# A two-layer gated cross-attention and mixture-of-experts kernel on one core: the preamble's work in another order

## The chip, the cores and the metric

The kernel runs on one core of a Trainium2 chip, in one launch. The metric is the device time in microseconds; the time before is the median of three runs, 305.04 us (304.7 to 305.37).

## What is computed

Two batches of 512 tokens of width 128 (`x`) and two contexts of 77 tokens pass through two layers, in float32. Each layer adds a gated cross-attention and then a gated feed-forward part (FFN) to `x`, each on a layer norm of it:

```
x = x + tanh(g_xattn[l]) * attention_l(layernorm(x), ctx)
x = x + tanh(g_ffn[l])   * ffn_l(layernorm(x))
# layer 0 attention, 16 heads of 8
q = softmax_head(x Wq.T + bq);  k = softmax_head(ctx Wk.T + bk);  v = ctx Wv.T + bv
out = (q + (q kv) / sum(q * sum_n k)) Wp.T + bp          with kv = k.T v for each head
# layer 0 FFN: 8 experts, the two best are weighted, all eight are computed
out = sum_e w[t,e] * (gelu(x W1[e] + b1[e]) W2[e] + b2[e])
# layer 1 attention: head h sees each STRIDE[h]-th key only, strides 1, 2, 4, 8 in turn; softmax(q k / sqrt 8) v
# layer 1 FFN: one shared and 8 routed experts, silu(gate) * up, down
```

## The kernel before

The program gives each engine its own list of instructions, written out by hand, and ties the lists together with semaphores. In the FFN loops a table, `PACE`, says at which loop index `u` an engine takes up a step of the attention of the other batch; each engine reads the same table, and an engine executes strictly in its own order.

**Preamble.** All that precedes the first expert: SP (SyncE) issues the loads, constants first, then the tokens `X` of batch 0 and four weight matrices, the tokens of batch 1 and four weights more, then the experts' weights in a ring of three buffers (`a_in`, `b_in`); a load into a used buffer waits until the pair before it has been split (`conv0`). The bias rows are loaded twice into two partitions; VectorE (DVE) makes of them, in `split_bias` (lines 1053 to 1062, three instructions for each half of the fields), one row rounded to `float32r` and one with the rest, so that a single matmul of two partitions adds a bias (`bias`, line 394). DVE then does the layer norm of batch 0 (`layer_stats`, `normalise`; the reciprocal root is GpSimd's `power`, line 304), the softmax of the context's keys, and the queries' softmax (`q_sub`, `q_norm`). TensorE transposes weights, context and tokens and makes keys, values and queries. `output(0)` closes the attention of batch 0, `resid(0)` adds it to `X`, and a second layer norm, a transpose (`turn_r`), the router's `logits` and ScalarE's `evac_r` lead to the first expert matmul, `up(0)`.

Two things for layer 1 are also made in the preamble. `Kb` (line 1091) are the keys of both batches, masked for each head, eight DVE instructions; `Vb` are the values picked for each stride by five matmuls (`vsel`, line 593) and masked by ten DVE instructions (`split_heads`, line 1108), and a column of ones (line 1122).

**FFN of layer 0.** For each batch 32 units `u` (8 experts, 4 chunks of 128 hidden columns). `up(u)` is three `float32r` matmuls (high times high, high times low, low times high; lines 390 to 392), ScalarE takes the gelu of the result, DVE the rounding and the rest (`hhi`, `hlo`, lines 1141 and 1143), and `down(u)` is three more. TensorE runs `up(u+2)` ahead of `down(u-1)`. GpSimd splits the expert weights (`rest0`, line 309) after ScalarE's `high0`, and adds the weighted expert results into `accT`. Between the first units stand `turn_w(0)`, `spread(0)` and `b2_sum(0)`, which bring the routing weights into place. During the first 32 units the attention of batch 1 is interleaved, during the second 32 layer 1's attention of batch 0.

**Layer 1** follows in the same manner.

Of the kernel before, what the change touches and what calls it, by code (L numbers as in the profile page):

```python
# [35 lines left out]
for _name, _w in (("ident", P), ("ones", P), ("heads", P), ("hmask", H), ("rank", NE), ("power", TB), ("parts", 2),  # L36
                  ("pick", SCORES), ("vmask", SCH * VW), ("spread", NE * P)):
    AT[_name] = _n
    _n += _w
# [18 lines left out]
def constants():  # L58
# [17 lines left out]
    a[0:2, AT["parts"]:AT["parts"] + 2] = [[0, -1], [1, 1]]  # L76
    for e in range(NE):
        for r in (e, NE + e):
# [10 lines left out]
            evac_q=14.5, output=16, resid=17, norm_r=18.5, turn_r=20, evac_r=22.5, logits=24, low=24, route=26,  # L89
            weights=28.5, r_exp=29.5, turn_w=29.5, evac_w=30, b2=31, acc_init=31.5),  # L90
    2: dict(back=3, resid_b=3, power_x=4, norm_x=6.5, turn_x=8, evac_x=8, qt=9, evac_qt=10, scores_0=10.5,
# [33 lines left out]
def build(nc, const, x, ctx, attn_w, cols, rows, tail_row, router_w, b2_twice, w1, w2, gate_up_w, down_w, out):  # L125
    with ExitStack() as stack:
# [23 lines left out]
        biasr = sb("biasr", [2, 6 * C], F32R)  # L150
        onesr = sb("onesr", [2, P], F32R)
# [20 lines left out]
        ks = sb("ks", [S, B * C])  # L172
        vs = sb("vs", [S, B * C])
# [7 lines left out]
        bias_raw, bias_rest = [d[0:2, 0:6 * C] for d in sdbuf]  # L181
# [5 lines left out]
        Kb = sb("Kb", [P, B, SCORES])  # L187
        V1 = sb("V1", [S, B * C])
# [3 lines left out]
        PT = [sb(f"PT{i}", [P, SCH * P]) for i in range(2)]  # L192
        orec = sb("orec", [P, 2 * TB, H])
# [28 lines left out]
        names = """const_in const2_in const3_in x0_in x1_in ctx_in raw0_in raw1_in vec_in row_in tail_in bias_part bias_set small_in spread_set  # L222
# [42 lines left out]
        def _(sp):  # L265
            sp.dma_start(cst[:, 0:EARLY], const[:, 0:EARLY]).then_inc(s["const_in"], 16)
            for i in range(2):
                sp.dma_start(X[:, i, :, :], x[i].rearrange("(p t) c -> p t c", t=TB)).then_inc(s[f"x{i}_in"], 16)
                sp.dma_start(wraw[:, 4 * i:4 * i + 4, :], attn_w[4 * i:4 * i + 4].rearrange("w p c -> p w c"))\
                  .then_inc(s[f"raw{i}_in"], 16)  # L270
                if i == 0:
                    sp.dma_start(vrows[:, :], cols).then_inc(s["vec_in"], 16)
                    sp.dma_start(trow[:, :], tail_row).then_inc(s["tail_in"], 16)
            for i in range(NE + NE + 1):
                if i == 1:
                    sp.dma_start(wr_sb[:, :, :], router_w.rearrange("p (l e) -> p l e", l=2)).then_inc(s["small_in"], 16)
# [25 lines left out]
        def _(pool):  # L302
# [34 lines left out]

            pool.wait_ge(s["const_in"], 16)
# [44 lines left out]
        def _(pe):  # L383
# [10 lines left out]
            def bias(dst, field, repeat):  # L394

                rhs = biasr[:, field * C:(field + 1) * C].unsqueeze(1).to_broadcast([2, repeat, C])
                return pe.matmul(dst, onesr[:, 0:dst.shape[0]], rhs, start=True, stop=False, skip_group_check=True)
# [6 lines left out]

            pe.wait_ge(s["const_in"], 16)
            pe.wait_ge(s["ctx_in"], 16)
            for b in range(B):
                turn(bank[2][:, b * S:(b + 1) * S], ctx_sb[:, b, :], S).then_inc(s["cx_ps"], 1)
# [66 lines left out]
            def turn_w(k):  # L475
                pe.wait_ge(s["w_done"], k + 1)
                pe.wait_ge(s["split_hi"], k + 1)
                for t in range(TB):
                    last = turn(bank[7 if k < 2 else 6][0:2 * NE, t * P:(t + 1) * P], wsplit[:, t, :, :].bitcast(F32).rearrange("p r e -> p (r e)"))
                last.then_inc(s["wT_ps"], 1)  # L480

            def b2_sum(k):

                pe.wait_ge(s["wT_done"], k + 1)
                pe.matmul(bank[4][:, :], b2x2[:, :], wT[:, k, :].bitcast(F32), start=True, stop=True).then_inc(s["b2_ps"], 1)
# [10 lines left out]
            def scores(k, i):  # L496
# [3 lines left out]
                if n == 0:  # L500
                    pe.wait_ge(s["kb_done"], 1)
# [41 lines left out]
            own.update(turn_o=turn_o, output=output, turn_r=turn_r, logits=logits, turn_w=turn_w, b2=b2_sum)  # L543


            turn_weights(0, bank[0])
            pe.wait_ge(s["cx_done"], 1)
            pe.wait_ge(s["wt_done"], 1)
            pe.wait_ge(s["bias_set"], 1)
            kv = bank[3][0:S, :]  # L550
            pe.matmul(kv, onesr[:, 0:S], biasr[:, BK0 * C:(BK0 + 2) * C].rearrange("p (m c) -> p m c", c=C)
                      .unsqueeze(2).to_broadcast([2, 2, B, C]), start=True, stop=False, skip_group_check=True)
# [8 lines left out]
            turn_x(0)  # L561
            queries(0)
# [14 lines left out]
            pe.wait_ge(s["bias_set"], 2)  # L577
# [7 lines left out]
            last.then_inc(s["k1_ps"], 1)  # L585
            turn_q(0)
            output(0)

            pe.wait_ge(s["const2_in"], 16)
            pe.wait_ge(s["k1_done"], 2)  # L590
            for m in range(SCH):
                w = min(P, SCORES - m * P)
                pe.matmul(bank[1 + m // 2][0:w, m % 2 * B * C:(m % 2 + 1) * B * C],
                          K("pick", SCORES)[0:S, m * P:m * P + w], V1[:, :], start=True, stop=True).then_inc(s["vsel_ps"], 1)
            turn_r(0)
            logits(0)


            def up(u):
# [6 lines left out]
                if u == 1:  # L606
                    pe.wait_ge(s["vsel_read"], 2)
# [5 lines left out]
            def spread(j):  # L613

                if j < 2:
                    pe.wait_ge(s["vsel_read"], min(4 + 2 * j, SCH))
                else:
                    pe.wait_ge(s["mult_done"], j - 1)
                pe.wait_ge(s["wT_done"], j // NE + 1)
                pe.matmul(bank[2 + j % 2][:, :], spreadr[:, j % NE * P:(j % NE + 1) * P], wT[:, j // NE, :],  # L620
                          start=True, stop=True).then_inc(s["wb_ps"], 1)

            def down(u):
                j, c = u // CH0, u % CH0
                pe.wait_ge(s["lo_done"], u + 1)
                if c == 0:
# [6 lines left out]
            for u in range(2 * U0):  # L633
                if u == 0:
                    turn_w(0)
                if u == 1:
# [87 lines left out]
        def _(act):  # L724

            act.dma_start(ctx_sb[:, :, :], ctx.rearrange("b s c -> s b c")).then_inc(s["ctx_in"], 16)
            act.dma_start(bias_raw, rows).then_inc(s["row_in"], 16)
# [110 lines left out]
            def spread_in(j):  # L838
# [3 lines left out]
                act.copy(wb[j % 2][:, :], bank[2 + j % 2][:, :]).then_inc(s["wb_done"], 1)  # L842

            for u in range(2 * U0):
# [9 lines left out]
                act.activation(hf[u % NHF][:, :], bank[u % 2][:, :], ACT.Gelu, bias=bias).then_inc(s["gelu_done"], 1)  # L854
                if u % CH0 == 3 and u // CH0 + 1 < 2 * NE:
                    spread_in(u // CH0 + 1)
                if u == 0:
                    evac_w(0)
                if u == 1:
                    spread_in(0)  # L860
                    acc_init(0)
# [53 lines left out]
        def _(dve):  # L915
# [130 lines left out]

            own = dict(resid_b=resid_b, norm_x=lambda k: normalise(2 * k), q_sub=q_sub, q_norm=q_norm)
# [28 lines left out]
            split_bias(1)  # L1076
            dve.wait_ge(s["bias_set"], 2)
# [167 lines left out]
```

## Time and profile before

| What | Before |
|---|---|
| median of the runs | 305.04 us (304.7 to 305.37) |
| profiled execution, span from first to last instruction | 301.9 us |
| profiled execution's own time | its span; no device time of that one execution is given beside it, and the median of the runs is 3.1 us above the span |
| TensorE (PE) busy | 266.4 us (88%) |
| VectorE (DVE) busy | 220.0 us (73%) |
| ScalarE (ACT) busy | 176.0 us (58%) |
| GpSimd (POOL) busy | 119.9 us (40%) |
| chain that ended last | PE 59%, DVE 26%, ACT 6%, issue 5% |

TensorE's busy time is modelled and covers matmuls that wait in its pipe, so 88% is not 88% of its peak. The granted clock is that of TensorE, 1.00 being 2.4 GHz and 0.50 being 1.2 GHz.

### The profile page before, as it was taken

Reading aid. Unit: us, or ns where it says so; the run is one execution under the profiler, and the core shown is the slowest. Engines: PE = TensorE matmul, PEld = TensorE weight load, DVE = VectorE, ACT = ScalarE, POOL = GpSimd, SP = SyncE. Lnnn points to the kernel's source line nnn. Section 1 sums busy time; section 2 is a strip of 40 time slices with the busy share of each in tenths; the row PEclk is TensorE's granted clock in tenths of the full one; section 3 lists DMA queues with packets and bytes.
Section 4 is the critical chain, followed back from the end, with each engine's and each line's share of the span. In section 5 each row is a group of like instructions: output and inputs, shape, how many; then the busy total and the mean of one; then the engine's idle time right before and its main releaser. Section 6 shows DMA issues by size and latency. Waiting matters only on the chain.

```text
span 301.9 us, 3690 instructions
## 1 busy us (share of the span) xinstructions
PE 266.4 (88%) x1145; PEld 195.1 (65%) x1145; DVE 220.0 (73%) x478; ACT 176.0 (58%) x304; POOL 119.9 (40%) x104
## 2 busy tenths in 40 slices
PE   2968679958999989989899979969799999999994
PEld 1757456726777756757678747636578776777782
DVE  3599794799689777999696798659644766575643
ACT  3327346864747587764976745723856565566552
POOL 0227570435132102554343481748134533556440
PEclk9999855997999999999999997999999999999999
DMA  7822430011000000031012010000000000010001
GB/s 218 271 69 72 140 107 15 0 53 54 0 0 0 3 0 0 0 104 54 2 53 54 0 52 0 2 0 0 2 0 2 0 0 2 0 35 2 2 0 35
DMA packets 11774, 10.60 MB, mean 35 GB/s; under 512 B 907, under 2 KB 9177, under 8 KB 11755
## 3 DMA queue, kind: packets, MB, share of 16 engines
q1 hardware_dynamic: 11586, 10.29, 11.4%
q8 instruction: 9, 0.15, 0.2%
q10 hardware_dynamic: 169, 0.09, 0.1%
q14 instruction: 10, 0.08, 0.1%
HBM read 9.85 MB, written 0.52 MB: 34 GB/s over the span
## 4 chain that ended last, share of the span: by engine, by line
PE 59%; DVE 26%; ACT 6%; issue 5%; POOL 2%; DMA 1%; SPq 0%; DVEq 0%; ACTq 0%
PE bank L390 14%; PE bank L392 12%; PE bank L391 12%; PE bank L386 5%; DVE hlo L1143 4%; DVE xn L937 3%; PE bank L529 3%; DVE Kb L1091 2%; PE bank L505 2%; PE bank L678 2%; PE bank L620 2%; DVE hhi L1141 2%; DVE prodbuf L1133 2%; DVE stats L926 1%; ACT hf L854 1%
## 5 line engine op out<-in xcount | busy, mean ns | idle before, releaser
L1143 DVE TENSOR_TENSOR hlo<-hf,hhi 128x512 fp32r<-128x512 f32 x64 | 54.1, 858 | 11.0 <-ACT hf L854 9.9
L854 ACT ACTIVATE hf<-bank,vcols 128x512 f32<-128x512 f32 x64 | 43.4, 691 | 10.0 <-DVE hlo L1143 8.6
L390 PE MATMUL bank<-hhi,wd_hi 128*128 128x512 f32 x100 | 42.6, 426 | 6.2 <-DVE hlo L1143 5.6
L336 POOL TENSOR_TENSOR accT<-accT,prodbuf 128x512 f32<-128x512 f32 x16 | 21.4, 1334 | 60.7 <-DVE prodbuf L1133 60.5
L1161 DVE TENSOR_TENSOR hf<-bank,prodbuf 128x512 f32<-128x512 f32 x36 | 24.8, 690 | 28.2 <-ACT prodbuf L881 28.1
L392 PE MATMUL bank<-hhi,wd_lo 128*128 128x512 f32 x100 | 39.7, 397 | 0.0
L391 PE MATMUL bank<-hlo,wd_hi 128*128 128x512 f32 x100 | 39.6, 396 | 0.0
L370 POOL TENSOR_TENSOR hlo<-hf,hhi 128x512 fp32r<-128x512 f32 x17 | 22.3, 1313 | 42.4 <-ACT hhi L887 42.4
L390 PE MATMUL bank<-xhi,wa_hi 128*128 128x512 f32 x72 | 33.9, 471 | 1.1 <-ACT hf L854 0.9
L392 PE MATMUL bank<-xhi,wa_lo 128*128 128x512 f32 x72 | 29.7, 412 | 0.0
L391 PE MATMUL bank<-xlo,wa_hi 128*128 128x512 f32 x72 | 29.6, 411 | 0.0
L881 ACT ACTIVATE prodbuf<-bank 128x512 f32<-128x512 f32 x36 | 21.5, 598 | 11.2 <-PE bank L392 9.7
L390 PE MATMUL bank<-xwhi,wa_hi 128*128 128x512 f32 x64 | 27.1, 424 | 0.6 <-DVE hf L1161 0.4
L390 PEld LDWEIGHTS bank<-hhi,wd_hi 128*128 128x128 f32 x100 | 19.5, 195 | 12.2 <-DVE hlo L1143 7.3
L851 ACT ACTIVATE hhi<-bank,vcols 128x512 fp32r<-128x512 f32 x32 | 22.1, 691 | 7.8 <-PE bank L392 7.8
L392 PE MATMUL bank<-xwhi,wa_lo 128*128 128x512 f32 x64 | 25.1, 392 | 0.0
L1141 DVE CAST hhi<-hf 128x512 fp32r<-128x512 f32 x32 | 20.0, 625 | 6.9 <-ACT hf L854 6.7
L391 PE MATMUL bank<-xwlo,wa_hi 128*128 128x512 f32 x64 | 25.0, 390 | 0.0
L361 POOL TENSOR_TENSOR xwlo<-wb,xwhi 128x512 fp32r<-128x512 f32 x16 | 20.7, 1297 | 10.0 <-ACT xwhi L873 10.0
L313 POOL TENSOR_TENSOR wa_lo<-a_in,wa_hi 128x512 fp32r<-128x512 f32 x8 | 11.6, 1453 | 32.5 <-ACT wd_hi L733 32.5
L887 ACT CAST hhi<-hf 128x512 fp32r<-128x512 f32 x36 | 22.1, 613 | 1.4 <-DVE hf L1161 1.4
L392 PEld LDWEIGHTS bank<-hhi,wd_lo 128*128 128x128 f32 x100 | 19.2, 192 | 4.4
(171 smaller groups left out, 532.9 us busy)
## 6 DMA issues: line engine op xcount, KB each, us to landing
a_in<-in_gate_up_w SPq DMA_DIRECT2D x9, 256.0 KB, 2.6
a_in<-in_w SPq DMA_DIRECT2D x8, 256.0 KB, 2.9
b_in<-in_w SPq DMA_DIRECT2D x8, 256.0 KB, 3.8
b_in<-in_down_w SPq DMA_DIRECT2D x9, 128.0 KB, 2.6
cst<-in_const SPq DMA_DIRECT2D x1, 652.0 KB, 6.7
X<-in_x SPq DMA_DIRECT2D x2, 256.0 KB, 3.8
accT<-in_attn_w SPq DMA_DIRECT2D x2, 256.0 KB, 4.2
out<-X SPq DMA_DIRECT2D x4, 128.0 KB, 1.8
```

Of the source, the lines that this page charges most:

```text
L336: pool.tensor_tensor(accT[:, b, :], accT[:, b, :], prod[j % 2][:, :], ALU.add).then_inc(s["accum_done"], 1)
L370: pool.tensor_tensor(hlo[v % NH][:, :], hf[v % NHF][:, :], hhi[v % NH][:, :].bitcast(F32), ALU.subtract)\
L390: pe.matmul(dst, w[0], x[0], start=start, stop=False, skip_group_check=True)
L391: pe.matmul(dst, w[0], x[1], start=False, stop=False, skip_group_check=True)
L392: return pe.matmul(dst, w[1], x[0], start=False, stop=stop, skip_group_check=True)
L851: act.activation(hhi[u % NH][:, :], bank[u % 2][:, :], ACT.Gelu, bias=bias)
L854: act.activation(hf[u % NHF][:, :], bank[u % 2][:, :], ACT.Gelu, bias=bias).then_inc(s["gelu_done"], 1)
L881: act.activation(sg[v % 2][:, :], bank[v % 2 * 2][:, :], ACT.Silu).then_inc(s["silu_done"], 1)
L887: act.copy(hhi[v % NH][:, :], hf[v % NHF][:, :]).then_inc(s["hmhi_done"], 1)
L1141: dve.tensor_copy(hhi[u % NH][:, :], hf[u % NHF][:, :]).then_inc(s["hi_done"], 1)
L1143: dve.tensor_tensor(hlo[u % NH][:, :], hf[u % NHF][:, :], hhi[u % NH][:, :].bitcast(F32), ALU.subtract)\
L1161: dve.tensor_tensor(hf[v % NHF][:, :], bank[v % 2 * 2 + 1][:, :], sg[v % 2][:, :], ALU.mult).then_inc(s["hm_done"], 1)
```

## The change

- SP loads the tokens of batch 0 ahead of the constants; the second four weights move ahead of the first expert's; the tokens of batch 1 move behind it; the large constant block for `vsel` moves behind the third expert's loads.
- The bias rows are loaded once, into one partition. ScalarE rounds them (`bhi`) ahead of its other work, GpSimd subtracts (`blo`) ahead of its first `power`, and `bias` is two matmuls of one partition. DVE's `split_bias` goes.
- TensorE gets filler matmuls (`warm`): 128x512, on a tile that DVE's first instruction sets, into bank 6.
- `Kb` of batch 0 is made by four DVE instructions at units 12 to 15 of the first FFN pass, that of batch 1 at units 0.5 to 2 of the second. `vsel` moves to unit 19, `split_heads` to units 20.5 to 23, the ones column (`vsum`) to 15.
- `turn_w(0)`, `spread(0)`, `b2_sum(0)` and their evacuations move from units 0 and 1 to units 2 and 3; `spread(0)` and `b2_sum` use other banks.

```diff
 PACE = {
+            kb_0=12, kb_1=13, kb_2=14, kb_3=15, vsum=15,
...
+            evac_q=14.5, output=16, resid=17, vsel=19, vsplit_0=20.5, vsplit_1=21, vsplit_2=21.5, vsplit_3=22, vsplit_4=23, norm_r=18.5, ...
...
+    2: dict(kb_0=0.5, kb_1=1, kb_2=1.5, kb_3=2, back=3, resid_b=3, ...
...
+            tokens(0)
+            sp.dma_start(cst[:, 0:EARLY], const[:, 0:EARLY]).then_inc(s["const_in"], 16)
+            weights(0)
+            sp.dma_start(vrows[:, :], cols).then_inc(s["vec_in"], 16)
+            sp.dma_start(trow[:, :], tail_row).then_inc(s["tail_in"], 16)
+            weights(1)
             for i in range(NE + NE + 1):
                 if i == 1:
+                    tokens(1)
...
+                if i == NRAW:
                     sp.dma_start(cst[:, EARLY:], const[:, EARLY:KEPT]).then_inc(s["const2_in"], 16)
...
+            pool.wait_ge(s["bias_hi"], 1)
+            pool.tensor_tensor(blo[:, :], brow, bhi[:, :].bitcast(F32), ALU.subtract).then_inc(s["bias_set"], 1)
             pool.wait_ge(s["const_in"], 16)
             power(0)
...
-                rhs = biasr[:, field * C:(field + 1) * C].unsqueeze(1).to_broadcast([2, repeat, C])
-                return pe.matmul(dst, onesr[:, 0:dst.shape[0]], rhs, start=True, ...)
+                for i, part in enumerate((bhi, blo)):
+                    rhs = part[:, field * C:(field + 1) * C].unsqueeze(1).to_broadcast([1, repeat, C])
+                    pe.matmul(dst, onesr[:, 0:dst.shape[0]], rhs, start=i == 0, ...)
+            def warm(n):
+                for _ in range(n):
+                    pe.matmul(bank[6][:, :], hhi[0][:, 0:P], hhi[0][:, :], start=True, stop=True)
...
+            def vsel(k):
+                pe.wait_ge(s["const2_in"], 16)
+                pe.wait_ge(s["x_done"], 2)
+                for m in range(SCH):
+                    w = min(P, SCORES - m * P)
+                    pe.matmul(bank[(6, 7, 4)[m // 2]][0:w, ...], K("pick", SCORES)[0:S, ...], V1[:, :], ...)
...
-                if n == 0:
-                    pe.wait_ge(s["kb_done"], 1)
+                if i == 0:
+                    pe.wait_ge(s["kb_done"], NC * (k - 1))
...
+            pe.wait_ge(s["warm_set"], 1)
+            warm(7)
...
+            warm(2)
             turn_weights(0, bank[0])
+            warm(2)
             (keys and values)
             turn_x(0)
+            warm(1)
             queries(0)
             (kcum, KVT, second weights, M2, K1, V1)
+            warm(6)
             turn_q(0)
             output(0)
...
-            for m in range(SCH):
...
+            warm(12)
             turn_r(0)
+            warm(1)
             logits(0)
             up(0)
             up(1)
             for u in range(2 * U0):
-                if u == 0:
+                if u == 2:
                     turn_w(0)
-                if u == 1:
+                if u == 3:
                     pe.wait_ge(s["spread_set"], 1)
                     spread(0)
                     b2_sum(0)
...
+            act.wait_ge(s["row_in"], 16)
+            act.copy(bhi[:, :], brow).then_inc(s["bias_hi"], 1)
...
+            def key_block(b, c):
+                n = KEYS[c]
+                if b + c == 0:
+                    dve.wait_ge(s["k1_done"], 2)
+                key = KT[:, b * S:(b + 1) * S][:, 0:S:STRIDE[c]].unsqueeze(1).to_broadcast([P, SLOTS, n])
+                dve.tensor_tensor(class_of(Kb[:, b, :], c, CLASS_AT[c]), key, wide(K("hmask", H)[...], n), ALU.mult)
+            own.update({f"kb_{c}": lambda k, c=c: key_block(k - 1, c) for c in range(NC)})
+            own.update({f"vsplit_{m}": lambda k, m=m: split_heads(m) for m in range(SCH)})
+            own.update(vsum=sum_columns)
+            dve.memset(hhi[0][:, :].bitcast(F32), 0.5).then_inc(s["warm_set"], 1)
             dve.wait_ge(s["x0_in"], 16)
-            dve.wait_ge(s["const_in"], 16)
-            dve.wait_ge(s["row_in"], 16)
-            split_bias(0)
             layer_stats(0)
+            dve.wait_ge(s["const_in"], 16)
             normalise(0)
...
-            split_bias(1)
-            dve.wait_ge(s["bias_set"], 2)
             q_sub(0)
...
-            dve.wait_ge(s["k1_done"], 2)
-            for b in range(B):
-                for c in range(NC):
...
             resid(0)
...
-            for m in range(3):
-                split_heads(m)
             route(0)
             weights(0)
-            for m in range(3, SCH):
-                split_heads(m)
...
```

## Rows read from the trace of the kernel before

**Rows 1.** Stretches: busy us and count of each engine, granted clock, DMA share, GB/s.

```profile
4.00:34.00 30.00, 23.69 (x89) 18.48 (x89) 24.48 (x52) 12.00 (x26) 12.34 (x10) 1.00 0.54 162
...
36.00:50.00 14.00, 11.31 (x31) 6.98 (x30) 10.55 (x39) 7.60 (x13) 6.36 (x5) 0.50 0.24 66
...
66.00:69.00 3.00, 0.00 (x0) 0.00 (x0) 2.96 (x3) 0.00 (x0) 3.00 (x3) 0.99 0.00 0
69.00:72.00 3.00, 2.72 (x6) 2.17 (x7) 2.97 (x5) 1.96 (x3) 1.36 (x1) 0.50 0.47 131
72.00:106.00 34.00, 34.00 (x156) 25.42 (x154) 27.65 (x54) 20.95 (x36) 7.87 (x6) 0.99 0.00 1
```

**Rows 2.** The chain that ended last: start, us, what.

```profile
14.19 1.31 DVE sd L1058
15.53 1.52 DVE biasr L1061
...
30.71 0.75 DVE X L945
...
33.06 1.02 POOL rstd L307
```

**Rows 3.** Timeline, VectorE up to the queries' softmax: start, us, instruction, [idle before].

```profile
4.54 0.35 DVE L1056 CAST biasr<-sd 2x384 fp32r<-2x384 f32 x1 [4.54 <-DMA X<-in_x]
...
5.90 0.85 DVE L926 BATCH_NORM_STATS2 stats<-X 128x6 f32<-128x128 f32 x4
...
8.58 1.12 DVE L937 TENSOR_SCALAR xn<-X,mv,rstd 128x128 f32<-128x128 f32 x4 [1.20 <-POOL rstd L307]
...
13.47 0.42 DVE L1075 TENSOR_TENSOR ks<-kd,kr 77x256 f32<-77x256 f32 x1
...
17.07 0.69 DVE L950 TENSOR_REDUCE qm<-bank 128x64 f32<-128x512 f32 x1
...
19.25 0.69 DVE L960 TENSOR_TENSOR sd<-sd,kcum 128x512 f32<-128x512 f32 x1
```

**Rows 4.** Timeline, TensorE: the same work in the preamble and in the FFN.

```profile
12.35 2.08 PE L429 MATMUL bank<-WT,xnT 128*128 128x128 f32 x8
...
23.63 1.11 PE L386 MATMUL bank<-cst,q 128*128 128x128 f32 x4 [1.21 <-DVE sd L967]
...
26.76 0.80 PE L453 MATMUL bank<-WT,q1T 128*128 128x128 f32 x2 [0.44 <-ACT q2T L753]
...
37.64 1.88 PE L471 MATMUL bank<-wr_sb,xnT 128*128 128x8 f32 x8
...
54.36 1.16 PE L429 MATMUL bank<-WT,xnT 128*128 128x128 f32 x8
...
83.73 0.49 PE L453 MATMUL bank<-WT,q1T 128*128 128x128 f32 x2
...
85.40 0.39 PE L454 MATMUL bank<-M,q2T 128*128 128x128 f32 x2
...
98.87 1.06 PE L471 MATMUL bank<-wr_sb,xnT 128*128 128x8 f32 x8
```

**Rows 5.** Timeline, the head of the FFN: `up(0)`, the first `hlo`, `up(5)`.

```profile
39.36 0.77 PE L390 MATMUL bank<-xhi,wa_hi 128*128 128x512 f32 x1
...
46.23 0.68 DVE L1143 TENSOR_TENSOR hlo<-hf,hhi 128x512 fp32r<-128x512 f32 x1
...
55.59 0.39 PE L391 MATMUL bank<-xlo,wa_hi 128*128 128x512 f32 x1
55.83 0.40 PE L392 MATMUL bank<-xhi,wa_lo 128*128 128x512 f32 x1
```

**Rows 6.** One line's instructions: duration ns min/median/max, first and last start, forms.

```profile
L1091 DVE TENSOR_TENSOR Kb<-KT,cst x8: 295/1248/1581, 23.5 to 29.5; 128x308 f32<-128x308 f32 x2, 128x156 f32<-128x156 f32 x2, 128x80 f32<-128x80 f32 x2, 128x40 f32<-128x40 f32 x2
L1108 DVE TENSOR_TENSOR Vb<-bank,cst x10: 277/281/284, 38.2 to 44.7; 128x128 f32<-128x128 f32 x8, 72x128 f32<-72x128 f32 x2
```

**Rows 7.** Costliest groups: busy, mean ns of one, idle before.

```profile
L313 POOL TENSOR_TENSOR wa_lo<-a_in,wa_hi 128x512 fp32r<-128x512 f32 x8 | 11.6, 1453 | 32.5 <-ACT wd_hi L733 32.5
```

More of the change, by code:

```diff
@@ L35 @@
 AT, _n = {}, 0
-for _name, _w in (("ident", P), ("ones", P), ("heads", P), ("hmask", H), ("rank", NE), ("power", TB), ("parts", 2),
+for _name, _w in (("ident", P), ("ones", P), ("heads", P), ("hmask", H), ("rank", NE), ("power", TB),
                   ("pick", SCORES), ("vmask", SCH * VW), ("spread", NE * P)):
@@ L88 @@
     1: dict(turn_x=1.5, evac_x=2, queries=3, q_sub=3.5, q_exp=6, q_norm=6.5, turn_q=11.5, power_r=13,
-            evac_q=14.5, output=16, resid=17, norm_r=18.5, turn_r=20, evac_r=22.5, logits=24, low=24, route=26,
+            kb_0=12, kb_1=13, kb_2=14, kb_3=15, vsum=15,
+            evac_q=14.5, output=16, resid=17, vsel=19, vsplit_0=20.5, vsplit_1=21, vsplit_2=21.5, vsplit_3=22, vsplit_4=23, norm_r=18.5, turn_r=20, evac_r=22.5, logits=24, low=24, route=26,
             weights=28.5, r_exp=29.5, turn_w=29.5, evac_w=30, b2=31, acc_init=31.5),
-    2: dict(back=3, resid_b=3, power_x=4, norm_x=6.5, turn_x=8, evac_x=8, qt=9, evac_qt=10, scores_0=10.5,
+    2: dict(kb_0=0.5, kb_1=1, kb_2=1.5, kb_3=2, back=3, resid_b=3, power_x=4, norm_x=6.5, turn_x=8, evac_x=8, qt=9, evac_qt=10, scores_0=10.5,
             scores_1=10.5, sub_0=11, sub_1=11.5, scores_2=11.5, sub_2=12, sub_3=12.5, scores_3=13, exp_0=14,
@@ L192, in build @@
         PT = [sb(f"PT{i}", [P, SCH * P]) for i in range(2)]
+        ks, vs = [PT[0][0:S, i * B * C:(i + 1) * B * C] for i in range(2)]
         orec = sb("orec", [P, 2 * TB, H])
@@ L457, in output @@
                 last.then_inc(s["y_ps"], 1)
+            def vsel(k):
[3 more added lines that the diff above has]
+                    w = min(P, SCORES - m * P)
+                    pe.matmul(bank[(6, 7, 4)[m // 2]][0:w, m % 2 * B * C:(m % 2 + 1) * B * C],
+                              K("pick", SCORES)[0:S, m * P:m * P + w], V1[:, :], start=True, stop=True).then_inc(s["vsel_ps"], 1)
             def turn_r(k):
@@ L484, in b2_sum @@
                 pe.wait_ge(s["wT_done"], k + 1)
-                pe.matmul(bank[4][:, :], b2x2[:, :], wT[:, k, :].bitcast(F32), start=True, stop=True).then_inc(s["b2_ps"], 1)
+                pe.matmul(bank[7][:, :], b2x2[:, :], wT[:, k, :].bitcast(F32), start=True, stop=True).then_inc(s["b2_ps"], 1)
             def back(k):
@@ L542, in _ @@
                 own[f"pv_{i}"] = lambda k, i=i: pv(k, i)
-            own.update(turn_o=turn_o, output=output, turn_r=turn_r, logits=logits, turn_w=turn_w, b2=b2_sum)
+            own.update(turn_o=turn_o, output=output, vsel=vsel, turn_r=turn_r, logits=logits, turn_w=turn_w, b2=b2_sum)
+            pe.wait_ge(s["warm_set"], 1)
+            warm(7)
+            pe.wait_ge(s["const_in"], 16)
+            pe.wait_ge(s["ctx_in"], 16)
+            for b in range(B):
+                turn(bank[2][:, b * S:(b + 1) * S], ctx_sb[:, b, :], S).then_inc(s["cx_ps"], 1)
+            warm(2)
             turn_weights(0, bank[0])
+            warm(2)
             pe.wait_ge(s["cx_done"], 1)
             pe.wait_ge(s["wt_done"], 1)
+            pe.wait_ge(s["bias_hi"], 2)
             pe.wait_ge(s["bias_set"], 1)
             kv = bank[3][0:S, :]
-            pe.matmul(kv, onesr[:, 0:S], biasr[:, BK0 * C:(BK0 + 2) * C].rearrange("p (m c) -> p m c", c=C)
-                      .unsqueeze(2).to_broadcast([2, 2, B, C]), start=True, stop=False, skip_group_check=True)
+            for i, part in enumerate((bhi, blo)):
+                pe.matmul(kv, onesr[:, 0:S], part[:, BK0 * C:(BK0 + 2) * C].rearrange("p (m c) -> p m c", c=C)
+                          .unsqueeze(2).to_broadcast([1, 2, B, C]), start=i == 0, stop=False, skip_group_check=True)
             for m in (1, 2):
@@ L625, in down @@
                 pe.wait_ge(s["lo_done"], u + 1)
-                if c == 0:
+                if c == 0 and j > 0:
                     pe.wait_ge(s["wb_done"], j + 1)
@@ L1084, in _ @@
             q_norm(0)
-            dve.wait_ge(s["k1_done"], 2)
-            for b in range(B):
-                for c in range(NC):
-                    n = KEYS[c]
-                    key = KT[:, b * S:(b + 1) * S][:, 0:S:STRIDE[c]].unsqueeze(1).to_broadcast([P, SLOTS, n])
-                    last = dve.tensor_tensor(class_of(Kb[:, b, :], c, CLASS_AT[c]), key,
-                                             wide(K("hmask", H)[:, c * SLOTS:(c + 1) * SLOTS], n), ALU.mult)
-            last.then_inc(s["kb_done"], 1)
             dve.wait_ge(s["cx_done"], 3)
```

113 lines of the change are left out of this document (47 added, 66 removed).

## The prediction, on record before the change ran

> **What bounds the kernel now.** I looked first at the stretches. From 72 us on TensorE has hardly a gap, while VectorE works 27.65 of 34 us [rows 1]: in the FFN the end is set by TensorE's stream, so what the preamble saves arrives at the end, and what the FFN takes on is paid where TensorE has no gap. The chain of waits comes next. In the preamble it runs through VectorE more than through TensorE: both long instructions of the second half of `split_bias` are on it (1.31 and 1.52 us), later `resid(0)` and GpSimd's `power` [rows 2]. Third, the timeline of TensorE, because of the clock. The column of granted clock prints 1.00 from 4 to 34 us [rows 1], but the eight instructions of the query projection take 2.08 us at 12.35 and 1.16 us at 54.36, and the router's eight 1.88 against 1.06 us [rows 4]. So nearly all of the preamble ran at 1.2 GHz although the column says full, and the 0.50 of 36 to 50 us [rows 1] is more of the same: TensorE reaches 2.4 GHz only inside the FFN. One more fall shows after 66 us, where TensorE does nothing for 3 us and then runs three at 0.50 [rows 1].
>
> **The change, part by part.** Times are in the trace of before; a gain is how much earlier a point is reached.
>
> *1. Up to `q_norm`.* The first half of `split_bias` holds VectorE from 4.54 to 5.90, ahead of the layer norm; the normalised tokens are done at 9.70 (8.58 + 1.12) [rows 3]. With it gone, and the tokens' load issued first, the statistics could be ready near 5. But GpSimd now does `blo` ahead of `power(0)`, and `power(0)` is queued behind it. `blo` has 768 columns; GpSimd's 512-column subtraction takes 1.45 us [rows 7], so some 2.2 us, if one partition costs what 128 do; from below 1.0 us, the 1.02 us that `power` takes for four columns [rows 2]. I take 2.0, nearer to the 512 columns. The rows had landed by 4.54 [rows 3]; with ScalarE's rounding before it (its own 1 us at most, as a row half as wide takes less), `blo` ends between 5.5 and 7.5, I take 6.4; then `power` 1.0 and normalise 1.1 give 8.6: gain 1.1 of the 1.36 removed. The constants land behind the tokens, but everything issued up to the first four weights is the same bytes, so those land when they did.
> The second half of `split_bias` lies between the end of `ks` (13.47 + 0.42 = 13.89) and `q_sub` at 17.07 [rows 3]: 3.2 us go. Next to be late is the query projection, ready at 14.43 (12.35 + 2.08) [rows 4]; it gains 1.1 from the tokens and 0.9 from the clock, if the fillers raise it, so that it comes before `ks`. `q_sub` then starts at about 11.5 and `q_norm` at 13.75 where it was 19.25 [rows 3]: gain 5.5, made of 1.1 + 3.2 and about 1.2 of clock. From the other side: with no clock and a late `blo`, 3.2.
> Against it stands GpSimd. `q_norm` used to run while GpSimd idled; 5.5 us earlier its first and last products meet the splits of experts 0 and 1. What that costs is seen at `Kb`: instructions of 295 ns at the least have a median of 1248 [rows 6], about one GpSimd instruction (1.45) [rows 7], because GpSimd was splitting weights then. Two such meetings cost 0.6: gain 4.9.
>
> *2. `turn_q` to `resid(0)`.* TensorE goes from 23.63 to the start of `resid(0)` at 30.71 [rows 4, 2]: 7.1 us. The output's 16 products and their bias go from about 25.5, the products alone from 26.76 to 30.6; in the FFN the same sixteen run from 83.73 to 85.79 [rows 4]. So 1.9 us off the products and 0.9 off the transposes (two groups of 1.11 us): 2.8 if the clock is up, nothing if not. The second bias matmul costs 0.24 (the spacing of two full-width matmuls) [rows 5] and is hidden behind the evacuation. `Kb` itself, 23.5 to 30.7, cost nothing here: it ended as the output did. Without it and without the clock the gain would be 0.
>
> *3. `resid(0)` to `up(0)`.* 30.71 to 39.36 [rows 2, 5]. At full clock the transpose gains 0.5, the router 0.8 and its bias product 0.3. `power(1)` is behind the splits of experts 1 to 3 on GpSimd, three times two instructions of 1.45 us or less [rows 7], which by my count end 0.4 us after the variance is there. Gain 1.2; with the clock down, -0.4. Sum to `up(0)`: 4.9 + 2.8 + 1.2 = 8.9, so it starts at 30.5.
>
> *4. The head of the FFN.* From `up(0)` to the last matmul of `up(5)` are 16.5 us (39.36 to 55.83) [rows 5], at 0.50 nearly throughout [rows 1]. TensorE waits there for the first `hlo`, at +6.9 us (46.23) [rows 5], behind `route`, `weights` and `normalise(2)` on VectorE. Four value products of 0.28 [rows 6] and the ones column leave that queue: it comes at +5.8. After it TensorE still owes `down(0)`, `turn_w`, `up(4)`, `down(1)`, `spread`, `b2_sum`, `spread`, the queries and `up(5)`: at full clock about twelve single matmuls at 0.24, 1.0 for `b2_sum`, 0.5 for `turn_w` and 1.5 for queries and biases, 6.1 us; so `up(5)` would be there at +12.6, a gain of 3.9. But the wait for the gelu table and for `hlo` leaves TensorE with some 1.4 us of work in five, the same picture as before 69 us [rows 1]. I expect a fall and some 3 to 4 us at half rate afterwards, 1.8 us lost: gain 2.1 (0 to 3.9). Together 11.0.
>
> *5. What the FFN takes on.* `vsel`: 5 x 256 = 1280 float32 columns. The query projection's 512 take 1.16 us [rows 4], about 0.95 without the pipe's end, so 2.4 us, paid in full, as TensorE has no gap there. It was free in the preamble, beside `resid`. Two more bias matmuls at 0.24: 0.5; those of layer 1 are hidden behind an evacuation. `Kb`: undisturbed a batch is about 1.0 us, from 0.3 for the smallest up; disturbed it was 3.65 (7.3 for eight) [rows 6]. Here GpSimd works about a quarter of the time (7.87 of 34 us) [rows 1], so I take 1.2. VectorE has 6.35 us to spare in 34 [rows 1], and takes on 1.2 for `Kb` of batch 0, 2.4 for `vsplit` (ten at 0.28 [rows 6], less overlap) and 0.4: this fits, with 0.2 lost to timing. `Kb` of batch 1 comes as VectorE nears its busiest stretch: 0.8 us lost. Sum 3.9; between 2.4 (the two TensorE terms less half) and 8.
>
> The sum against the profiled execution: 301.9 - 11.0 + 3.9 = 294.8; with the 3.1 us by which the median lies above that span, 297.9. I say 298.0.
>
> **The Trainium skill at one place.** The price of a meeting above is read from `Kb`. The Trainium skill, "SBUF — State Buffer", section "SBUF: two separate sides", says that VectorE and GpSimd share a pair of ports as an exclusive lock, also against VectorE instructions with two SBUF inputs, and that the loser waits for the whole instruction. The trace agrees: the `Kb` median of 1248 ns is one GpSimd instruction, and the value products, which read PSUM, kept 277 to 284 ns. By that rule the moved `Kb` could cost a GpSimd instruction each, 8 x 1.25 us; this is the second rival below.
>
> **The rivals.**
> - *The fillers don't hold the clock.* For it: TensorE worked 23.69 of 30 us in the preamble [rows 1] and most of that at 1.2 GHz. Against it: the fillers close most gaps. Then the gains are 4.3 - 0.6, 0, -0.4 and 1.1, 4.4 in all, less 3.9: 304.5.
> - *Slower: the masked keys and values stall the FFN.* Place: units 12 to 15, 20 to 23 and 32 to 34. Each `Kb` instruction there waits for GpSimd as it did in the preamble (7.3), `vsplit` and ones add 2.8, TensorE's own additions 2.9: 13.0 against a gain of 11.0, so 307.0. It decides from the point where VectorE has no idle time left in a unit. For it: 8 VectorE instructions at 1248 ns [rows 6]. Against it: GpSimd's share of the FFN is a quarter [rows 1], and each of its additions follows a VectorE product.
> - *The clock stays up through the head of the FFN too.* Gain 8.9 + 3.9 = 12.8, cost 3.3: 295.5.
>
> **How the numbers follow.** The forecast 0.56, its own range 295.5 to 301.5; the full clock 0.20; no clock 0.14; slower 0.10. The range reaches from 293.5 (full clock and the low cost of part 5) to 303.5 (parts 2 and 3 half lost and a cost of 6). Below 293.5 and above 303.5 about 0.2 is left. Within 0.2% of 305.04, 0.6 us, is what a measurement can't tell from no change: a third of the no-clock case lies there, 0.04; faster 0.85, slower 0.11.
>
> **What would show it.** `q_sub` directly after `ks`, at 11 to 12.5 us; `blo` ahead of `power(0)` at about 4.5 to 6.5; the query projection's eight instructions at about 1.2 us, not 2.1; `up(0)` at 29.5 to 32; a granted clock of 0.50 again just after that; `up(5)` at 43 to 47; ten vsel matmul instructions in a gapless stream at unit 19; `Kb` at 0.3 to 0.5 us each. I am wrong if the preamble's matmuls keep the duration of 1.2 GHz, if `up(0)` isn't 7 us earlier, or if TensorE's gaps around units 12 to 15 and 32 to 36 grow by more than 3 us.

## The result and the profile after

The changed kernel takes 299.99 us (median; 299.51 to 301.05) against 304.87 for the kernel before: ratio 0.985, 95% interval 0.983 to 0.988, 4.9 us less. The spans of the two profiled executions, 301.9 and 298.6 us, differ by 3.3. In each of these runs of the changed kernel the time is 1.8 us above its span (300.36 against 298.6 in the profiled one), not 3.1. In all later runs of the kernel before it is 1.8 too (303.66 against 301.9 in one of them), so the execution profiled there took about 303.7, a quick one. One run of e7, 298.4 us, was in a slow state and is left out of its figures.

Where the time went can be read from a few points that both programs pass.

| Point | Before | Forecast | After | Earlier by |
|---|---|---|---|---|
| normalised tokens done | 9.70 | 8.6 | 9.40 | 0.3 |
| `q_sub` starts | 17.07 | 11.5 | 12.25 | 4.8 |
| `q_norm` starts | 19.25 | 13.75 | 14.42 | 4.8 |
| `turn_q` starts | 23.63 | 18.7 | 20.23 | 3.4 |
| `resid(0)` starts | 30.71 | 23.0 | 27.04 | 3.7 |
| `up(0)` starts | 39.36 | 30.5 | 34.96 | 4.4 |
| last matmul of `up(5)` starts | 55.83 | 44.8 | 49.36 | 6.5 |
| `spread` ahead of `vsel` (unit 19) | 89.86 | | 83.92 | 5.9 |
| next `spread` (unit 23) | 96.52 | | 92.62 | 3.9 |
| end of the span | 301.9 | 294.8 | 298.6 | 3.3 |

These are the lines of the timeline after the change that answer to [rows 3 to 5], with `blo`, the last product of `q_norm` and the fillers ahead of `turn_q`:

```profile
5.15 1.82 POOL L347 TENSOR_TENSOR blo<-Kb,bhi 1x768 fp32r<-1x768 f32 x1 [4.71 <-ACT bhi L832]
8.28 1.12 DVE L965 TENSOR_SCALAR xn<-X,mv,rstd 128x128 f32<-128x128 f32 x4 [1.29 <-POOL rstd L315]
10.94 1.16 PE L440 MATMUL bank<-WT,xnT 128*128 128x128 f32 x8
12.25 0.68 DVE L978 TENSOR_REDUCE qm<-bank 128x64 f32<-128x512 f32 x1
14.42 1.05 DVE L988 TENSOR_TENSOR sd<-sd,kcum 128x512 f32<-128x512 f32 x1
16.10 1.62 PE L413 MATMUL bank<-hhi 128*128 128x512 f32 x6
18.42 1.76 DVE L995 TENSOR_TENSOR sd<-sd,qs 128x512 f32<-128x512 f32 x1
20.23 1.12 PE L396 MATMUL bank<-cst,q 128*128 128x128 f32 x4 [2.50 <-DVE sd L995]
27.04 0.75 DVE L973 SCALAR_TENSOR_TENSOR X<-bank,tg,X 128x512 f32<-128x512 f32 x1 [6.87 <-PE bank L465]
...
33.30 1.81 PE L493 MATMUL bank<-wr_sb,xnT 128*128 128x8 f32 x8
34.96 0.77 PE L400 MATMUL bank<-xhi,wa_hi 128*128 128x512 f32 x1
41.06 0.69 DVE L1159 TENSOR_TENSOR hlo<-hf,hhi 128x512 fp32r<-128x512 f32 x1
...
49.36 0.39 PE L402 MATMUL bank<-xhi,wa_lo 128*128 128x512 f32 x1
```

The query projection runs at 2.4 GHz (1.16 us for the eight), the transposes of `q` at 1.2 (1.12 for four), the router mostly at 1.2 again (1.81). The stretches say when the clock went; the columns are those of [rows 1]:

```profile
6.00:16.00 10.00, 9.04 (x58) 6.58 (x57) 7.60 (x16) 4.52 (x11) 4.49 (x4) 1.00 0.80 247
16.00:20.00 4.00, 1.72 (x10) 1.13 (x8) 3.90 (x5) 2.72 (x6) 1.85 (x2) 0.97 0.44 127
20.00:24.00 4.00, 3.76 (x13) 2.71 (x14) 0.17 (x1) 1.77 (x4) 3.76 (x3) 0.50 0.32 78
24.00:28.00 4.00, 4.00 (x21) 3.79 (x21) 0.92 (x2) 2.41 (x4) 2.51 (x2) 0.68 0.65 192
28.00:32.00 4.00, 2.07 (x11) 1.43 (x10) 2.80 (x16) 0.00 (x0) 1.01 (x1) 1.00 0.41 130
32.00:36.00 4.00, 3.55 (x17) 3.00 (x16) 2.37 (x14) 2.11 (x4) 2.96 (x3) 0.67 0.00 0
36.00:40.00 4.00, 2.41 (x6) 1.45 (x5) 3.79 (x8) 3.36 (x5) 2.97 (x3) 0.50 0.45 132
```

From 16 to 20 us TensorE works 1.72 of 4 us, its six fillers over at 17.72, and it enters the transposes and the output at 0.50. It is up at 28 to 32 and down again before `up(0)`.

The FFN's part is one place. These are TensorE's lines around unit 19, after and then before:

```profile
83.92 0.50 PE L646 MATMUL bank<-wT,spreadr 16*128 16x512 f32 x1
84.35 2.42 PE L476 MATMUL bank<-V,cst 77*128 77x256 f32 x10
86.42 0.58 PE L400 MATMUL bank<-xhi,wa_hi 128*128 128x512 f32 x1
...
92.62 0.50 PE L646 MATMUL bank<-wT,spreadr 16*128 16x512 f32 x1
```

```profile
89.86 0.50 PE L620 MATMUL bank<-wT,spreadr 16*128 16x512 f32 x1
...
96.52 0.50 PE L620 MATMUL bank<-wT,spreadr 16*128 16x512 f32 x1
```

8.70 us from one `spread` to the next after, 6.66 before: the five value products cost 2.04 us of TensorE's stream, in full. The moved keys cost hardly anything; their line, and under it that of e5, where they are back in the preamble (columns of [rows 6]):

```profile
L1081 DVE TENSOR_TENSOR Kb<-KT,cst x8: 216/304/474, 71.1 to 115.8; 128x308 f32<-128x308 f32 x2, 128x156 f32<-128x156 f32 x2, 128x80 f32<-128x80 f32 x2, 128x40 f32<-128x40 f32 x2
```

```profile
L1081 DVE TENSOR_TENSOR Kb<-KT,cst x8: 211/1310/1542, 20.2 to 27.3; 128x308 f32<-128x308 f32 x2, 128x156 f32<-128x156 f32 x2, 128x80 f32<-128x80 f32 x2, 128x40 f32<-128x40 f32 x2
```

### The profile page after: what moved, and what is told of

Same layout as the page of the kernel before. It is cut to its first block, busy times and chain, and to the rows that moved or that the text cites. A ratio compares the mean times of both kernels' runs of the same rounds, so it can differ in the third digit from the quotient of the medians.

```text
span 298.6 us, 3765 instructions
## 1 busy us (share of the span) xinstructions
PE 268.2 (90%) x1184; PEld 196.4 (66%) x1184; DVE 213.5 (71%) x473; ACT 176.7 (59%) x305; POOL 121.3 (41%) x105
## 4 chain that ended last, share of the span: by engine, by line
PE 61%; DVE 24%; ACT 6%; issue 5%; POOL 3%; DVEq 0%; ACTq 0%; POOLq 0%
PE bank L400 14%; PE bank L402 12%; PE bank L401 12%; PE bank L396 5%; DVE hlo L1159 4%; DVE xn L965 3%; PE bank L553 3%; PE bank L529 2%; DVE hhi L1157 2%; PE bank L704 2%; DVE prodbuf L1149 2%; DVE stats L954 1%; PE bank L646 1%; PE bank L413 1%; POOL accT L344 1%
## 5 line engine op out<-in xcount | busy, mean ns | idle before, releaser
L380 POOL TENSOR_TENSOR hlo<-hf,hhi 128x512 fp32r<-128x512 f32 x17 | 22.3, 1312 | 42.5 <-ACT hhi L915 42.5
L879 ACT ACTIVATE hhi<-bank,vcols 128x512 fp32r<-128x512 f32 x32 | 22.1, 691 | 10.3 <-PE bank L402 10.3
L915 ACT CAST hhi<-hf 128x512 fp32r<-128x512 f32 x36 | 22.1, 613 | 1.4 <-DVE hf L1177 1.4
L901 ACT CAST xwhi<-wb 128x512 fp32r<-128x512 f32 x16 | 9.9, 621 | 20.1 <-DVE wb L1170 20.1
```

The source lines that it names most:

```text
L380: pool.tensor_tensor(hlo[v % NH][:, :], hf[v % NHF][:, :], hhi[v % NH][:, :].bitcast(F32), ALU.subtract)\
L879: act.activation(hhi[u % NH][:, :], bank[u % 2][:, :], ACT.Gelu, bias=bias)
L915: act.copy(hhi[v % NH][:, :], hf[v % NHF][:, :]).then_inc(s["hmhi_done"], 1)
```

## The experiments

All ratios are to the kernel before, on the same chip, with a 95% interval. The experiments ran on three chips, on which the kernel before took 303.9 to 305.3 us, so ratios are compared and not times.

**e1: no fillers; e9: the kernel before with the fillers alone.** In e1 `warm` issues nothing:

```diff
-                for _ in range(n):
+                for _ in range(0):
```

> The changed kernel with none of its filler matmuls. Theory: the fillers raise the clock from about 6 to 20 us, and that buys about 1.5 us up to q_norm, 0.5 in the transposes and the output's end and 0.3 at the second layer norm, so without them up(0) comes 2 to 3 us later (37 to 38 us in place of 34.96), the query projection takes 2.1 us again, and the time is about 302 (ratio to before about 0.991). Rival: VectorE's chain alone sets the preamble and the fillers are worth nothing: 300, ratio 0.985. Second rival: nearly the whole gain is the clock: 304, ratio 0.997.

e9 adds `warm`, its tile and its calls to the kernel before, at the same places.

> The kernel before with the changed kernel's fillers in the same places and nothing else of the change. Theory: the fillers are worth 3 us in the changed kernel (it gives 303.0 without them against 300.0), and less here, because VectorE's split_bias holds q_sub until 17 us whatever TensorE does: about 302.5 to 303.5 (ratio 0.991 to 0.995), with q_sub still at 16.5 to 17 us. So the two parts need each other. Rival: the fillers alone bring their full 3 us or more: 300 to 302 (0.985 to 0.989). Other rival: they are in the way of the chain: 305 or more (1.00).

Measured: e1 0.995 (0.993 to 0.998), 303.04 us; e9 0.996 (0.994 to 0.998), 303.0. The fillers alone are worth about 0.4%, the rest of the change without them about 0.5%, both together 1.5% when first measured and 1.3% (e11). The theory behind e1 was right that the fillers matter, but put their worth too low: `up(0)` is at 38.40 (37 to 38 were expected), the theory's 0.991 lies outside the interval and the 0.997 of the second rival, nearly the whole gain from the clock, inside it. For e9 the effect is a little smaller than expected. One reason for the sum is in two lines each, the query projection and `q_sub`, first e1, then e9:

```profile
13.72 2.08 PE L440 MATMUL bank<-WT,xnT 128*128 128x128 f32 x8
15.84 0.69 DVE L978 TENSOR_REDUCE qm<-bank 128x64 f32<-128x512 f32 x1 [0.97 <-PE bank L440]
```

```profile
11.26 1.16 PE L437 MATMUL bank<-WT,xnT 128*128 128x128 f32 x8
...
15.98 0.69 DVE L963 TENSOR_REDUCE qm<-bank 128x64 f32<-128x512 f32 x1
```

With the bias work gone and the clock down, `q_sub` waits for TensorE (15.80). With the clock up and the bias work still there, the projection is done at 12.42 and `q_sub` waits 3.5 us for VectorE to finish `split_bias` (its last instruction, at 14.45, takes 1.50). Only with both away does it start at 12.25.

Other parts of the change hide behind the two figures as well. At `up(0)` e1 is 1.0 us earlier than before, e9 2.5, the changed kernel 4.4. e1 is 3.4 us earlier at the last matmul of `up(5)` (52.41 for 55.83) and then pays for what the FFN takes on. e9 is only 0.8 earlier there (55.00). Two of its old parts get in the way, one ahead of `up(0)` and one behind it:

```profile
22.41 7.30 DVE L1105 TENSOR_TENSOR Kb<-KT,cst 128x308 f32<-128x308 f32 x8
28.00 0.39 PE L462 MATMUL bank<-M,q2T 128*128 128x128 f32 x2
29.63 0.74 DVE L958 SCALAR_TENSOR_TENSOR X<-bank,tg,X 128x512 f32<-128x512 f32 x1
...
42.75 1.02 PE L386 MATMUL bank<-cst,wsplit 128*16 128x128 f32 x4 [4.24 <-DVE wsplit L1024]
```

The output's last product is done at 28.39, but `resid(0)` waits behind the masked keys, some 1.1 us. In the FFN `turn_w(0)` still stands at unit 0 and holds TensorE for VectorE's `wsplit`, 4.24 us (2.00 in the kernel before); after it the clock is at 0.50. No run undoes the move of `turn_w`, `spread` and `b2_sum` by itself.

**e2: more fillers ahead of `turn_q`.**

```diff
-            warm(6)
+            warm(15)
```

> The changed kernel with 15 fillers in place of 6 ahead of the transposes of q. Theory: the clock fell at 19.9 us because TensorE had nothing to do from 17.7 to 20.2; with 15 fillers it is busy until about 19.5, the transposes and the output run at 2.4 GHz (turn_q to resid 4.3 us in place of 6.8), up(0) comes 2.0 to 2.5 us earlier, time about 297.5 (ratio 0.976). Rival: fillers of this length are queued ahead of turn_q and delay it by as much as they gain, or ScalarE's evacuations bound this stretch: 299.5 to 301 (0.982 to 0.987).

Measured 0.980 (0.977 to 0.982), 298.2 us, a little less than expected. The profiled execution is the quickest of the six (296.29):

```profile
15.95 3.68 PE L413 MATMUL bank<-hhi 128*128 128x512 f32 x15
20.09 0.66 PE L396 MATMUL bank<-cst,q 128*128 128x128 f32 x4 [0.46 <-DVE sd L995]
...
24.52 0.75 DVE L973 SCALAR_TENSOR_TENSOR X<-bank,tg,X 128x512 f32<-128x512 f32 x1 [4.48 <-PE bank L465]
```

`turn_q` to `resid(0)` takes 4.4 us in place of 6.8, as the prediction had counted with the clock up. The rival falls: `turn_q` isn't delayed (20.09 for 20.23).

**e4: GpSimd splits expert 1 after `q_norm`.**

```diff
             for e in range(4):
+                if e == 1:
+                    pool.wait_ge(s["qsm_done"], 2)
                 rest0(e)
```

> The changed kernel with GpSimd's split of expert 1 made to wait until q_norm is done. Theory: the last product of q_norm, 1.76 us beside GpSimd's split in the changed kernel, takes 0.69 again; turn_q starts 1.1 us earlier and with it up(0), as long as power(1), queued behind the splits of experts 1 to 3, is not late: GpSimd was idle 2.5 us ahead of it, so it has room for the 1.0 us of delay; time about 299 (ratio 0.981). Rival: the later splits make the loads of experts 4 and 5, or power(1), late, and nothing is gained: 300 to 301 (0.984 to 0.988).

Measured 0.978 (0.975 to 0.981), 297.66 us, more than expected:

```profile
18.59 0.68 DVE L997 TENSOR_TENSOR sd<-sd,qs 128x512 f32<-128x512 f32 x1
19.33 0.66 PE L398 MATMUL bank<-cst,q 128*128 128x128 f32 x4 [1.43 <-DVE sd L997]
19.35 1.27 POOL L321 TENSOR_TENSOR wa_lo<-a_in,wa_hi 128x512 fp32r<-128x512 f32 x1 [4.26 <-ACT wd_hi L761]
...
23.75 0.75 DVE L975 SCALAR_TENSOR_TENSOR X<-bank,tg,X 128x512 f32<-128x512 f32 x1 [4.48 <-PE bank L467]
```

The product takes 0.68 again, not 1.76, and GpSimd's split begins right after it. TensorE's wait shrank from 2.50 to 1.43 us with it, and in this execution the clock held: 4.4 us to `resid(0)`. So about 1 us is the meeting itself, and the rest, by this one execution, the clock that the shorter gap kept. The Trainium skill, "SBUF — State Buffer", section "SBUF: two separate sides", has the loser of the shared ports wait for the other's whole instruction; the trace of the changed kernel agrees, 1.08 us more for the product beside a split of 1.48 that had begun 0.27 earlier.

**e5: the keys back in the preamble; e6: the constants ahead of the tokens.** Two undone parts:

```diff
-            kb_0=12, kb_1=13, kb_2=14, kb_3=15, vsum=15,
+            vsum=15,
...
+            for b in range(B):
+                for c in range(NC):
+                    key_block(b, c)
             dve.wait_ge(s["cx_done"], 3)
             resid(0)
```

> The changed kernel with the eight Kb instructions back in the preamble, between q_norm and resid(0); everything else as changed. Theory: they take 7 to 8 us there, each waiting for one of GpSimd's splits, from 20.2 to about 28, so resid(0), at 27.04, comes 0.5 to 1 us later; the FFN gets back the 0.3 us that the second pass lost; time 300 to 300.8 (ratio to before 0.984 to 0.987). So moving the keys paid only by a little. Rival: the keys in the FFN cost several microseconds as VectorE has no room there: 297 to 298 (0.975 to 0.978). Other rival: their move into the FFN was the main gain, as GpSimd's splits and power(1) are held up by them too: 302 and more (0.992).

```diff
-            tokens(0)
             sp.dma_start(cst[:, 0:EARLY], const[:, 0:EARLY]).then_inc(s["const_in"], 16)
+            tokens(0)
```

> The changed kernel with the constants loaded ahead of the tokens again. Theory: the tokens' statistics come about 0.3 us later, but power(0) is queued behind blo until 6.97 us and the normalised tokens are no later: 300, the same as the changed kernel (0.985). Rival: the order of the loads matters, 0.3 to 0.5 us go on: 300.5 (0.987), or the constants' earlier landing helps the first transposes: 299.5 (0.983).

Measured: e5 0.986 (0.982 to 0.990), e6 0.982 (0.978 to 0.986); neither differs from the changed kernel by more than the intervals. In e5 the eight keys run from 20.2 to 27.4, and `resid(0)` starts at 27.43, 0.4 later: they take 7.2 us beside GpSimd and almost nothing of it counts, because the output, at 1.2 GHz, ends hardly sooner. That holds only with the clock down: in e2 `resid(0)` starts at 24.52, long before such keys would be done, and in e9 it does wait for them. In e6 `power(0)` starts at 7.10, after at 7.15, both behind `blo`.

**e3: the value products early.** The five matmuls stand behind four fillers, in place of the six, in banks 1 to 3; VectorE masks them ahead of `resid(0)`.

```diff
-            warm(6)
+            warm(4)
+            vsel(0)
             turn_q(0)
...
+            dve.wait_ge(s["const2_in"], 16)
+            for m in range(SCH):
+                split_heads(m)
             dve.wait_ge(s["cx_done"], 3)
             resid(0)
```

> The changed kernel with the five value products (vsel) put where the 6 fillers were (behind 4 fillers), into banks 1 to 3, and the ten value instructions of VectorE in its idle time ahead of resid(0); units 19 to 23 of the FFN have neither. Theory: the FFN gets back the 2.0 us that were lost at unit 19 in the changed kernel, and the products keep TensorE busy ahead of turn_q as fillers would, so turn_q to resid gains up to 2.4 us more: 295.5 to 298 (ratio 0.969 to 0.977). Rival: the ten instructions delay resid(0) or the 2 us come back as waits on VectorE later in the FFN: 299 to 300 (0.981 to 0.984).

Measured 0.974 (0.970 to 0.977), 296.33 us, as expected. The two `spread` of unit 19 and 23 are at 83.05 and 89.72, 6.67 us apart, so the 2.04 us are back, and VectorE's ten instructions run from 20.0 to 22.1, where it had been idle until 27.04. But `resid(0)` comes at 26.14 only, for the clock fell in the middle of the way, although TensorE had worked 5.23 of the 6 us before:

```profile
16.00:22.00 6.00, 5.23 (x27) 3.55 (x25) 5.92 (x14) 3.44 (x8) 3.93 (x3) 1.00 0.26 84
22.00:23.00 1.00, 0.60 (x3) 0.60 (x4) 0.07 (x1) 1.00 (x3) 1.00 (x2) 0.65 0.52 121
23.00:25.00 2.00, 2.00 (x11) 2.00 (x11) 0.00 (x0) 1.32 (x2) 2.00 (x3) 0.50 0.70 207
```

**e7: e3 and e4 together.** Both diffs.

> The value products early (as in e3) and GpSimd's split of expert 1 after q_norm (as in e4), together. Theory: they are independent, so the gains over the changed kernel add: 3.6 us from the first, 2.0 from the second, less what both owe to the same thing, the clock held up to turn_q: about 295 (ratio 0.968). Rival: both gain by the clock alone, so together they give what e3 gives: 296.3 (0.974).

Measured 0.973 (0.968 to 0.978), median 297.6, runs from 293.9 to 298.0. Inconclusive between the two: the interval holds 0.968 and 0.974. The profiled execution is the quickest (span 292.1, `up(0)` at 31.59).

**e8: e7 and more fillers.**

```diff
-            warm(12)
+            warm(20)
             turn_r(0)
-            warm(1)
+            warm(4)
             logits(0)
...
             up(1)
+            for _ in range(6):
+                pe.matmul(bank[7][:, :], xhi[:, 0, 0:P], xhi[:, 0, :], start=True, stop=True)
```

> As e7, with 20 fillers in place of 12 ahead of turn_r, 4 in place of 1 ahead of the router, and 6 products of xhi with itself into bank 7 between up(1) and the units, so that TensorE has no long gap up to the FFN. Theory: the clock no longer falls around 31 us and the head of the FFN (up(0) to up(5), 14.4 us in the changed kernel, most of it at half rate) takes 12.5 to 13: 293 to 294 (ratio 0.962 to 0.966). Rival: the router's products and the wait for gelu let the clock fall all the same and the fillers only delay turn_r and up(2): 295 to 297 (0.970 to 0.976).

Measured 0.965 (0.962 to 0.969), 293.95 us, all runs between 293.8 and 295.4, nearest to the theory. The granted clock stays at 1.00 up to unit 8; the dip that the kernel before has at 69 us comes around 60 here:

```profile
4.00:32.00 28.00, 25.88 (x141) 19.41 (x140) 20.26 (x62) 14.50 (x31) 14.95 (x13) 1.00 0.63 187
32.00:44.00 12.00, 10.44 (x47) 7.02 (x47) 9.05 (x23) 8.06 (x14) 4.85 (x4) 1.00 0.27 76
44.00:58.00 14.00, 9.72 (x42) 6.68 (x41) 12.79 (x15) 10.79 (x17) 5.87 (x5) 1.00 0.09 30
58.00:62.00 4.00, 3.38 (x8) 2.67 (x9) 3.97 (x6) 2.36 (x4) 1.70 (x2) 0.57 0.29 98
```

From the first matmul of `up(0)` to the last of `up(5)` it takes 13.0 us (32.20 to 45.18), 14.4 in the changed kernel. But e7's quickest execution took as long as e8's (293.93 and 293.84 us) and needs 13.1 us for this stretch, although its `up(0)` and `up(1)` ran at 1.2 GHz. What the added fillers seem to bring is that every run is like the quickest; there is no trace of e7's slower runs that could show it.

**e10: as e8, and the splits of experts 4 to 7 later.**

```diff
             for e in range(4, NE):
+                if e == 4:
+                    pool.wait_ge(s["lo_done"], 2)
                 rest0(e)
```

> As e8, and GpSimd's splits of experts 4 to 7 wait for the second hlo. Theory: route and weights of batch 0 have three instructions that waited for GpSimd's splits (0.78, 1.31 and 1.19 us where 0.2 to 0.5 is the undisturbed time); without the splits the gelu starts 0.3 to 1 us earlier and the first hlo 1 to 1.5 us earlier: 292.5 to 293 (ratio 0.959 to 0.962). Rival: the splits then meet the first hhi and hlo of the FFN, or make experts 4 to 7 late, and nothing is gained: 294 to 295 (0.965 to 0.968).

Measured 0.964 (0.961 to 0.967), 293.33 us: not apart from e8. The mechanism is there, an instruction of `route` and the first `hlo`, but so is the rival's, further on; e8 first, then e10:

```profile
33.12 1.29 DVE L1018 TENSOR_TENSOR rt<-lg,top 128x32 f32<-128x32 f32 x1
38.28 0.69 DVE L1164 TENSOR_TENSOR hlo<-hf,hhi 128x512 fp32r<-128x512 f32 x1
```

```profile
32.79 0.18 DVE L1020 TENSOR_TENSOR rt<-lg,top 128x32 f32<-128x32 f32 x1
35.74 0.69 DVE L1166 TENSOR_TENSOR hlo<-hf,hhi 128x512 fp32r<-128x512 f32 x1 [0.19 <-ACT hf L886]
38.06 1.35 DVE L1166 TENSOR_TENSOR hlo<-hf,hhi 128x512 fp32r<-128x512 f32 x1 [0.56 <-ACT hf L886]
40.69 1.39 DVE L1164 CAST hhi<-hf 128x512 fp32r<-128x512 f32 x1 [1.28 <-ACT hf L886]
```

The first `hlo` is 2.5 us earlier, `spread(2)` (unit 7) 1.25 (50.07 for 51.32), and `spread(3)` (unit 11) 0.1 later (63.85 for 63.72): all given back on the way.

**e11: the changed kernel again.**

> The changed kernel once more, beside the two others on the same chip, so that their times can be compared with it directly: 0.985 of before, as measured first.

0.987 (0.984 to 0.991), 300.33 us. In its profiled execution the router's eight products take 1.06 us where the first one shows 1.81: the clock falls at other places from one execution to the next.

## Why the prediction was right, and where it was not

The direction and the range held (299.99 in 293.5 to 303.5), but the forecast, 298.0, counted on a gain of 7 and 4.9 came; and by one of its own signs it was wrong, for `up(0)` is 4.4 us earlier and not 7. By its own steps:

- **Step 1, up to `q_norm`.** 4.8 found for 5.5: `blo` took 1.82 for 2.0, but its input came later than counted (it starts at 5.15), so the tokens gained 0.3 and not 1.1. (`veps`, which the statistics end with, ran beside `blo` and took 1.47 us where 0.17 is its time alone, a meeting that the sum left out.) The meetings of `q_norm` with GpSimd were mis-sized: 0.6 in the sum, 0.36 + 1.07 = 1.4 in the trace (1.05 and 1.76 for 0.69), and e4 confirms the larger one. The lower bound, 3.2 without the clock, was wrong. With the projection ready at 14.43 its own rows allow 17.07 - 14.43 = 2.6, and e1 has 19.25 - 18.33 = 0.9, for TensorE becomes the bound: its projection starts 1.4 us later than before (13.72 for 12.35), as the weights' transposes start 0.55 later in that trace and two more bias matmuls, which this step didn't count, take 0.4 each.
- **Step 2, `turn_q` to `resid(0)`: this is the step that failed.** It put 2.8 us on a clock held up by the fillers; 0.3 came (6.8 for 7.1). The bridge of six fillers was 2.5 us too short, and the longer `q_norm` made the gap wider. e2 gets 4.4 us for the stretch with nine more fillers.
- **Step 3.** 0.7 for 1.2; the router ran mostly at 1.2 GHz.
- **Step 4, the head of the FFN.** 2.1 found, 2.1 said, with the expected fall of the clock; in part by luck. The first `hlo` came at +6.1 for +5.8, and with the clock up e8 takes 13.0 us for 12.6, so the fall cost 1.4 and not 1.8. e1 takes 14.0 without a filler, e9 18.2 with the fillers and the old order: the gain is that of the other order. What the later `turn_w` and the shorter queue of VectorE each do in it isn't separated.
- **Step 5.** 3.2 found (6.5 at `up(5)`, 3.3 at the end) for 3.9. `vsel` 2.04 for 2.4; the keys and the rest 1.1 for 1.5. The rival by which the moved keys stall the FFN fell: 304 ns against 1310 in e5.
- **The span.** Gains and costs sum to 3.3 in the profiled executions; 1.3 of the 3.1 us by which the median was put above the span was an execution quicker than the median. So the span was missed by 3.8 us (298.6 for 294.8) and the median by 2.0, which is luck.
- **The range.** The conditions given for its ends make 294.6 (a gain of 12.8, a cost of 2.4) and 302.0 (9.0 and 6), not 293.5 and 303.5. The result lies between these too.

The rival "no clock" was right for the output and wrong for the queries; e1 shows what it would have been, by its ratio 303.6, 0.9 less than it was given. What makes the clock fall in e3 with TensorE nearly always at work stays open; in the profiled execution of e7, the same with GpSimd's split out of the way, it held (`resid(0)` at 23.72).

## What to carry to other kernels

Two things that hide each other have to be removed together: the fillers alone gave 0.4%, the rest of the change without them 0.5%, both 1.3 to 1.5%. So undo parts one at a time before calling one useless, and follow each gain down the chain to where it ends, as e9's 2.5 us at `up(0)` that were 0.8 at `up(5)`. Ahead of `turn_q` the fillers that ended 2.5 us short of it lost the clock and those that ended 0.5 short kept it; look for the gap behind the last filler in the trace after, not only for the matmuls before it. Better than a filler is work that has to be done anyway: the value products cost 2.04 us in the FFN's stream and nothing ahead of `turn_q`, and with it, GpSimd's split out of VectorE's way and longer bridges the kernel takes 293.95 us (e8), by the ratios 2% less than the changed one.

## What the runs showed of the hardware that was not expected

The column of granted clock prints 1.00 until the first change that it has a record of, also where the rows run at 1.2 GHz: in the changed kernel the matmuls before about 5.6 us do, seven fillers in 3.36 us, where six take 1.62 at 16.10. In e3 the clock fell at 22.3 us after 5.23 busy us in 6, with value products of 77 rows among them, while e2, with fillers of 128 rows there, kept it. The 77 rows alone don't decide it: e7 and e8 have the same products there and kept it, without the 0.65 us that TensorE waits ahead of `turn_q` in e3. And one GpSimd instruction on one partition of 768 columns took 1.82 us, 2.4 ns a column, about what a split of 128 partitions takes in e4 (1.27 us for 512 columns, 2.5 ns).
